# Group variance of a quantized 3x3 convolution block: three averaged column pairs replaced by one, summed beforehand on ScalarE

### What is the reference?

```python
def reference(x, W, b):                      # x (16, 56, 56, 256), W (3, 3, 256, 256), f32
    t = 0.7 * mean(abs(W))
    alpha = sum(abs(W)[abs(W) > t]) / count(abs(W) > t)
    w_q = alpha * sign(sign(W + t) + sign(W - t))
    # group norm, 32 groups of 8 channels, over rows, columns and the group's channels
    g = x.reshape(16, 56, 56, 32, 8)
    m = mean(g, axis=(1, 2, 4)); s = var(g, axis=(1, 2, 4))
    n = ((g - m) / sqrt(s + 1e-5)).reshape(x.shape)
    return x + relu(conv3x3_same(n, w_q) + b)
```

### Which lines change?

The two halves of the squares, divided by the pixel count, are added to dev2 by four one-column activations of ScalarE (two for each half of the channels, the second pair after the first), and TensorE averages that one sum over the groups. The second block matrix, with the pixel count in it, is no longer made.

```diff
--- before.py
+++ after.py
@@ -72,7 +72,6 @@
         ones = sb("ones", [P, P])
         ones16 = sb("ones16", [P, P], F16)
         group_avg = sb("group_avg", [P, P])
-        group_avg_px = sb("group_avg_px", [P, P])
         eps = sb("eps", [P, 1])
         bias = sb("bias", [P, HALVES])
         sums = sb("sums", [P, HALVES])
@@ -82,6 +81,7 @@
         neg_group = sb("neg_group", [P, HALVES])
         mean6 = sb("mean6", [P, 2, HALVES])
         dev2 = sb("dev2", [P, HALVES])
+        spread = sb("spread", [P, 2, HALVES])
         std = sb("std", [P, HALVES])
         inv0 = sb("inv0", [P, HALVES])
         corr = sb("corr", [P, HALVES])
@@ -137,6 +137,8 @@
         neg_avg = sem("neg_avg")
         mean_made = sem("mean_made")
         dev_made = sem("dev_made")
+        spread_step = sem("spread_step")
+        spread_made = sem("spread_made")
         var_avg = sem("var_avg")
         std_made = sem("std_made")
         stat_step = sem("stat_step")
@@ -246,20 +248,16 @@
             pool.memset(ones16[:, :], 1.0).then_inc(consts_made, 1)
             pool.memset(eps[:, :], EPS).then_inc(consts_made, 1)
             pool.memset(group_avg[:, :], 1.0 / GROUP_CH).then_inc(consts_made, 1)
-            pool.memset(group_avg_px[:, :], 1.0 / GROUP_CH / PIXELS).then_inc(consts_made, 1)
-            at = 6
-            for g in (group_avg, group_avg_px):
-                g_view = g[:, :].rearrange("p (g e) -> p g e", e=GROUP_CH)
-                pool.wait_ge(consts_made, at)
-
-                pool.affine_select(out=g_view, in_=g_view, compare_op=ALU.is_ge, fill=0.0, base=0,
-                                   pattern=[[-GROUP_CH, P // GROUP_CH], [0, GROUP_CH]],
-                                   channel_multiplier=1).then_inc(consts_made, 1)
-                pool.wait_ge(consts_made, at + 1)
-                pool.affine_select(out=g_view, in_=g_view, compare_op=ALU.is_ge, fill=0.0, base=GROUP_CH - 1,
-                                   pattern=[[GROUP_CH, P // GROUP_CH], [0, GROUP_CH]],
-                                   channel_multiplier=-1).then_inc(consts_made, 1)
-                at += 2
+            g_view = group_avg[:, :].rearrange("p (g e) -> p g e", e=GROUP_CH)
+            pool.wait_ge(consts_made, 5)
+
+            pool.affine_select(out=g_view, in_=g_view, compare_op=ALU.is_ge, fill=0.0, base=0,
+                               pattern=[[-GROUP_CH, P // GROUP_CH], [0, GROUP_CH]],
+                               channel_multiplier=1).then_inc(consts_made, 1)
+            pool.wait_ge(consts_made, 6)
+            pool.affine_select(out=g_view, in_=g_view, compare_op=ALU.is_ge, fill=0.0, base=GROUP_CH - 1,
+                               pattern=[[GROUP_CH, P // GROUP_CH], [0, GROUP_CH]],
+                               channel_multiplier=-1).then_inc(consts_made, 1)
             for slot in range(ZSLOTS):
                 if slot == 1:
                     pool.wait_ge(excess_made, 1)
@@ -347,6 +345,19 @@
                 act.activation(edge(GB, 0, TILES - 1), x_edge(slot, 2, TILES - 1), ACT.Identity,
                                bias=mean[:, h:h + 1], scale=-1.0).then_inc(edges_made, 1)
 
+
+            def spreads(i):
+                act.wait_ge(dev_made, 2 * i + 2)
+                act.wait_ge(squared, 4 * i + 4)
+                for part in range(2):
+                    if part:
+                        act.wait_ge(spread_step, 2 * i + 2)
+                    for h in range(HALVES):
+                        ins = act.activation(spread[:, part, h:h + 1], squares[:, part, h:h + 1], ACT.Identity,
+                                             scale=1.0 / PIXELS,
+                                             bias=spread[:, 0, h:h + 1] if part else dev2[:, h:h + 1])
+                        ins.then_inc(spread_made if part else spread_step, 1)
+
             def deviation(i):
                 act.wait_ge(var_avg, i + 1)
                 act.activation(std[:, :], PS[:, B_STATS, VAR_AT:VAR_AT + HALVES], ACT.Sqrt, bias=eps[:, :]
@@ -393,7 +404,7 @@
             sizes()
             sum_excess()
             count_kept()
-            act.wait_ge(consts_made, 10)
+            act.wait_ge(consts_made, 7)
             for u in range(HALVES):
                 channel_sum(u)
                 channel_mean(u)
@@ -403,6 +414,7 @@
             group_mean(0)
             channel_squares(1, 0)
             channel_squares(1, 1)
+            spreads(0)
             deviation(0)
             act.wait_ge(pads_zero, 1)
             for turn, (u, places, region) in enumerate(FIRST_INNER):
@@ -423,6 +435,7 @@
             group_mean(1)
             channel_squares(3, 0)
             channel_squares(3, 1)
+            spreads(1)
             for u in range(2, UNITS + 1):
                 ka, kb, before = 2 * u - 5, 2 * u - 4, 2 * u - 6
                 ahead = u + 2
@@ -451,6 +464,8 @@
                 if ahead < UNITS:
                     channel_squares(ahead, 0)
                     channel_squares(ahead, 1)
+                    if u % 2:
+                        spreads(ahead // 2)
                 if ka >= 0:
                     relu_outer(ka)
             for k in range(2 * UNITS - 3, BLOCKS):
@@ -756,11 +771,8 @@
                 stats(NEG_AT, HALVES, [(group_avg[:, :], neg_mean[:, :])]).then_inc(neg_avg, 1)
 
             def group_var(i):
-                pe.wait_ge(dev_made, 2 * i + 2)
-                pe.wait_ge(squared, 4 * i + 4)
-                stats(VAR_AT, HALVES, [(group_avg[:, :], dev2[:, :]),
-                                       (group_avg_px[:, :], squares[:, 0]),
-                                       (group_avg_px[:, :], squares[:, 1])]).then_inc(var_avg, 1)
+                pe.wait_ge(spread_made, 2 * i + 2)
+                stats(VAR_AT, HALVES, [(group_avg[:, :], spread[:, 1, :])]).then_inc(var_avg, 1)
 
             def product(k, i, bank, fresh):
                 v, c = k // 2, k % 2
@@ -811,7 +823,7 @@
                 product(k, 0, B_Y0, False)
                 product(k, 5, B_Y3, False).then_inc(m05_done, 1)
 
-            pe.wait_ge(consts_made, 10)
+            pe.wait_ge(consts_made, 7)
             pe.wait_ge(pads_zero, 1)
             zeros = Z[:, 0, 0, 0, 0]
             pe.matmul(PS[:, B_Y0, 0:NPOS], ones16[:, :], zeros[:, 0:NPOS], start=True, stop=True)
```

### Where does the old version spend its time?

How to read it: one execution, slowest core, us unless ns; L and a number is a source line. 1 busy time by engine, 2 the same in 40 slices (tenths; PEclk the granted TensorE clock), 3 DMA queues, 4 the chain that set the end, 5 groups by cost and what they waited for, 6 DMA issues and landing times.

```text
span 865.0 us, 11867 instructions
## 1 busy us (share of the span) xinstructions
PE 793.5 (92%) x4755; PEld 468.3 (54%) x4755; DVE 765.6 (89%) x878; ACT 556.6 (64%) x650; POOL 60.4 (7%) x82
## 2 busy tenths in 40 slices
PE   3053999999999999999999999999999999999993
PEld 1022555556565655556565655556565655555551
DVE  4996999999999999999999999999999999997330
ACT  5677767667766667667776667667776667443221
POOL 1000000000000000000000000000000000000000
PEclk9997999999999999999999999999999999999997
DMA  8023467777776766777777767777877767555566
GB/s 332 0 85 131 121 175 197 210 204 219 191 218 189 211 170 186 206 203 216 196 214 204 207 165 196 198 201 210 224 186 210 205 173 193 115 132 134 145 147 151
DMA packets 23671, 157.27 MB, mean 182 GB/s; under 512 B 2752, under 2 KB 2752, under 8 KB 19520
## 3 DMA queue, kind: packets, MB, share of 16 engines
q0 software_dynamic: 9216, 51.38, 33.6%
q1 hardware_dynamic: 14400, 105.13, 31.6%
HBM read 105.12 MB, written 51.38 MB: 181 GB/s over the span
## 4 chain that ended last, share of the span: by engine, by line
PE 89%; DVE 7%; issue 2%; DMA 1%; ACT 1%; POOLq 0%; POOL 0%; SPq 0%; DVEq 0%; ACTq 0%
PE PS L772 87%; PE PS L749 1%; DMA Z<-w 1%; DVE Z L603 1%; DVE Y L484 1%; DVE GB L553 1%; DVE GB L562 0%; DVE U L595 0%; DVE filt L481 0%; DVE U L585 0%; DVE U L588 0%; DVE U L599 0%; DVE U L475 0%; DVE U L582 0%; ACT unread L322 0%
## 5 line engine op out<-in xcount | busy, mean ns | idle before, releaser
L772 PE MATMUL PS<-Z,filt 128*128 128x392 f16 x4608 | 777.3, 331 | 27.1 <-DVE Z L603 15.5
L772 PEld LDWEIGHTS PS<-Z,filt 128*128 128x128 f16 x4608 | 450.1, 98 | 346.1 <-issue 22.1
L603 DVE SCALAR_TENSOR_TENSOR Z<-U,scale,Z 128x3136 f16<-128x3136 f32 (+1 forms) x66 | 168.9, 2586 | 1.7 <-ACT Z L358 1.7
L391 ACT ACTIVATE Y<-PS,bias,alpha 128x784 f32<-128x784 f32 x64 | 64.3, 1005 | 161.8 <-PE PS L772 161.7
L358 ACT ACTIVATE Z<-U,scale 128x3136 f16<-128x3136 f32 (+1 forms) x66 | 141.2, 2186 | 12.3 <-DVE U L599 5.7
L379 ACT ACTIVATE M<-PS 128x784 f32<-128x784 f32 x64 | 52.3, 816 | 98.2 <-PE PS L772 98.2
L275 POOL DMA_DIRECT2D Y<-x x64 | 55.4, 866 | 774.2 <-ACT Y L391 762.4
L322 ACT ACTIVATE unread<-X,neg_mean 128x1568 f32<-128x1568 f32 x64 | 102.2, 1597 | 3.3 <-ACT unread L322 0.4
L305 ACT ACTIVATE X<-X 128x3136 f32<-128x3136 f32 x32 | 89.9, 2809 | 0.0
L629 DVE TENSOR_TENSOR PS_sum<-M,PS 128x784 f32<-128x784 f32 x64 | 61.7, 964 | 23.7 <-PE PS L772 23.7
L386 ACT ACTIVATE Y<-Y,bias,alpha 128x784 f32<-128x784 f32 x64 | 66.1, 1033 | 0.4 <-DVE Y L637 0.4
(11 more groups left out here) (84 smaller groups left out, 267.0 us busy)
## 6 DMA issues: line engine op xcount, KB each, us to landing
X<-x SPq DMA_DIRECT2D x32, 1568.0 KB, 7.6
Y<-x POOLq DMA_DIRECT2D x64, 784.0 KB, 6.9
out<-Y SPq DMA_DIRECT2D x64, 784.0 KB, 3.4
Z<-w SPq DMA_DIRECT2D x3, 768.0 KB, 6.4
bias<-b SPq DMA_DIRECT2D x1, 1.0 KB, 16.9
```

The costliest lines, as they stand in the source:

```text
L391: act.activation(Y[:, k % YSLOTS, 0:TILE:TILE - 1], PS[:, B_Y0:B_Y3 + 1, 0:NPOS], ACT.Relu, bias=bias[:, c:c + 1], scale=alpha[:, :]).then ...
L603: dve.scalar_tensor_tensor(z_rows(slot, 1, h, places), U[:, from_places], scale[:, u // 2 % 2, h:h + 1], z_rows(slot, 0, h, places), ALU.m ...
L772: ins = pe.matmul(PS[:, bank, 0:NPOS], filt[:, i, kw, half, c * P:(c + 1) * P], Z[:, slot, part, half, PLACE[i], first + kw * TILES:first ...
```

### What were the times without the change?

| | |
|---|---|
| median of 3 runs | 866.13 us (866.1 to 866.59) |
| profiled execution, its own time | 866.8 us |
| profiled execution, span of its instructions | 865.0 us |
| TensorE busy | 793.5 us, 92% |
| VectorE busy | 765.6 us, 89% |
| ScalarE busy | 556.6 us, 64% |
| GpSimd busy | 60.4 us, 7% |
| mean granted TensorE clock | 0.984 of full speed |

### Did it help?

Change in run time: -0.46%.

| | before | after |
|---|---|---|
| median, first measurement (6 runs each) | 866.12 us (865.8 to 866.59) | 862.26 us (861.73 to 862.62) |
| profiled execution, span | 865.0 us | 860.9 us |
| TensorE busy | 793.5 us | 786.1 us |
| VectorE busy | 765.6 us | 765.4 us |
| ScalarE busy | 556.6 us | 571.8 us |

The ratio is 0.9954, with a 95% interval of 0.9941 to 0.9967: 3.9 us faster, where 5.0 were forecast (861.1 us). The time lies in the stated range of 859.6 to 863.2 us.

A forecast was written before the change was run, and what follows sets the result against it. The prediction took TensorE's gapless stream from 86.2 us on as the bound, with VectorE at 96%. It summed 866.1 - 6.2 + 1.1 = 861.0 us and predicted 861.1 us, range 859.6 to 863.2.

The forecast's parts named there:

- The two products take 0.44 us of the stream, 14 times, 6.2 us.: Gapless stage: dropping two fp32 products of the squares per image shortens TensorE's stream by 0.44 us, 6.2 us over fourteen images.
- Without a gap: From 86.2 us on TensorE was said to work with no gap, busy for all of 330 to 430 us at full clock.
- The alternative size, 0.36 us by the weight loads' spacing: Gapless stage: a saving of 0.36 rather than 0.44 us per image, for a total of about 862 us.
- In the gapless stage the additions fit into ScalarE's idle time.: Four activations per image, estimated at 1.1 us, run while ScalarE idles 1.80 us ahead of the outer rows' ReLU, costing nothing.
- The strongest way to slower: Additions overrun ScalarE's idle time in every image and VectorE delays TensorE: 10.3 us more, 876.4 us; slower had chance 0.04.
- In the second image the additions hold the restart by 1.1 us, and the products saved there vanish.: Second image: additions ahead of unit 2's edges lengthen the chain to TensorE's restart by 1.1 us; TensorE's wait swallows the saving.
- For the first image the forecast expected no change: First image: VectorE reaches the scale steps well after the deviation is ready, so nothing changes.
- The sum, 861.0 us.: Whole kernel: 866.1 less 6.2 for the removed products plus 1.1 for the later restart gives 861.0 us.

### Why was the prediction right?

The main cause of the measured gain is the one that was forecast: TensorE's stream became shorter by two small fp32 products for each image that falls into its gapless stage, the time behind TensorE's restart in the second image, in which it is always busy. That took 0.45 us off each image, from 48.49 to 48.04 us, and 6.25 us off the whole; 1.08 us of it went to a later restart of TensorE in the second image.

**"The two products take 0.44 us of the stream, 14 times, 6.2 us."** Right. TensorE is busy for all of this stage at the full clock (2.4 GHz), so a product out of its stream is time off the end. "Without a gap" was not true to the end: ahead of its last 24 products TensorE waits 2.19 us for VectorE, in the kernel before and in the changed one. The forecast had no word on it, and it cost nothing, since all fourteen pairs stand ahead of it and the wait stayed the same. Thirteen images went from 630.38 to 624.56 us and the stage behind them lost another 0.43, together 6.25 us. With only the products removed, and nothing added on ScalarE (a kernel that leaves the mean's deviation and half of the squares out of the variance), the kernel took 860.6 against 866.5 us, 5.9 us less. The alternative size, 0.36 us by the weight loads' spacing, was not the right one: the distance between the starts of the neighbouring products counted. Why two columns of data cost this much no run here tests. What the trace shows is that each product brings its block matrix along, in two loads of 128x128 fp32 weights of 188 to 192 ns each, where a load of f16 weights takes 98 ns; the loads overlap (four of them lie within 0.53 us), so these durations do not add up to the 0.22 us. The Trainium skill, page "TensorE: Matmul & The Clock Gate", section "Weight-path perf modes — Fast Weight Load (FWL) and DoubleRow", says that the fast weight load is not used for fp32 weights; the durations of the two loads here agree with that.

**"In the gapless stage the additions fit into ScalarE's idle time."** Right. Four one-column activations lengthened ScalarE's work by 1.08 us per image, of the 1.80 us in which it waited for TensorE; 0.72 us are left. With the additions alone, and all three products kept, an image took 48.49 us, as before, and the whole 1.2 us more (867.7 against 866.5). The strongest way to slower, a delay handed on by VectorE in each image, did not come about: TensorE had no wait there.

**"In the second image the additions hold the restart by 1.1 us, and the products saved there vanish."** Right, in size too. From the group mean of that image to TensorE's restart it is 14.87 us without the additions and 15.95 with them; with the additions moved behind the two edge activations it is 14.88 again, with everything else of the change kept. With the products removed and no additions it is 14.88 as well, so the removal gains nothing there. In whole time the moved additions were not told apart from the unmoved ones: measured beside each other, 860.69 against 861.29 us, with single runs that overlap. For the first image the forecast expected no change, and none is seen: up to the group mean of the second image it took 70.72 and 70.87 us with the change, 71.34 and 70.81 us before it.

**The sum, 861.0 us.** The terms, 6.2 less 1.1, give 5.1 us of gain (the forecast itself was put at 861.1 us), and the two measurements of the change 3.9 us (862.26 against 866.12, interval 2.9 to 5.1) and 5.5 us (861.29 against 866.83, interval 4.5 to 6.7). In the first pair of traces the forecast's stages changed by 6.25 less 1.08, 5.17 us of gain; 1.07 us were taken back by stages for which the forecast had no term, and which vary between executions of one kernel. In the profiled executions the stretch of 72 products behind the restart took 13.68 us before and 14.58 after, since TensorE was granted the low clock (1.2 GHz) for longer, up to about 92 us instead of 90; and from the issue of the last transfer that adds x to an output tile to that of the store behind it it was 7.39 us before and 8.18 after; the start was 0.62 us shorter. In second traces of the same two kernels these were 13.32 and 13.90, and 7.41 and 7.40 us. In the changed kernel each of the two stages thus differed by 0.7 to 0.8 us from one execution to the other, and the range of 859.6 to 863.2 us had room for it. Whether the low clock after the restart lasts a little longer in all kernels but the one before is open: 13.9 to 14.6 us in six traces against 13.3 and 13.7 in two. If it does, it is a cost of up to about 0.7 us (the difference of the averages of the two kernels) that the forecast put at nothing.

### What carries over to other kernels?

Where one engine has no gap, look for its smallest instructions and measure them by the distance between the starts of their neighbours: a product of two columns was worth 0.22 us here. Work moved to an engine that waits is free only where its wait is longer than the work; check each place where it lands, the start above all, and put it behind whatever there releases the others. Four tiny activations ahead of two edge activations cost 1.08 us of a 6.2 us gain; behind them they cost the restart nothing, though in whole time (0.6 us) that did not stand clear of the noise. For a gain near half a per cent, compare stages between common marks in two traces of each kernel, since single stages of one kernel differed by 0.5 to 0.8 us.

### What did the runs show of the hardware?

- TensorE's clock fell to 1.2 GHz in the second image, where TensorE does nothing but the small products for some 15 us ahead of its restart, and stayed there beyond it. In the windows of 2 us, and 1 us behind 90 us, the granted clock of the kernel before was 0.50 from 78 to 88 us, 0.56 from 88 to 90 and 1.00 from 90 us; of the changed kernel it was 0.50 from 76 to 92 us, and 0.98 in the microsecond behind it. In a second trace of the changed kernel, with the same wait of 9.73 us, it was back at 1.00 at 91 us. The Trainium skill, page "TensorE: Matmul & The Clock Gate", section "What's actually happening", says of a kernel's first matmuls that the number at the low clock varies from run to run for the same kernel; behind this wait in the middle of a kernel the two traces of the changed kernel agree, with 14.58 and 13.90 us for the same 72 products.
- At the end TensorE waits 2.19 us for VectorE ahead of its last 24 products. In seven of the eight traces these took 5.83 or 5.84 us, part of it at the low clock (granted clock of the changed kernel 0.50 from 844 to 846 us); in the trace of the kernel that has the additions and keeps all three products they took 4.15 us at the full clock (1.00 from 848 to 852 us), so that the last transfer that adds x to an output tile went out 1.7 us sooner after the last group mean than with the same products in the kernel before (122.01 against 123.69 us). Why the clock stayed high in that one trace no run here shows. The changed kernel's row, and then that of the kernel with the additions and all three products, both of TensorE's timeline:

```profile
841.89 5.84 PE L784 MATMUL PS<-Z,filt 128*128 128x392 f16 x24 [2.19 <-DVE PS L659]
```

```profile
848.38 4.15 PE L791 MATMUL PS<-Z,filt 128*128 128x392 f16 x24 [2.19 <-DVE PS L664]
```

- From the issue of the last transfer that adds x to an output tile to that of the store behind it, it was 6.98 to 8.57 us, in eight traces of almost the same work.
